# Inverse sums as eight rows by one transpose, spread over the partitions by on-chip transfers

## The edit

The sums and inverses are laid out by head and then tile. One transpose turns the 128 x 8 inverses into eight rows of 128 in bank 5, ahead of the transposes of the second head. ScalarE copies the rows to `inv_rows`, now ahead of the evictions of the third to fifth group of transposed probabilities. The SyncE queue issues eight transfers for each pair, from one row of `inv_rows` to 64 partitions of `inv_wide` each, after the last multiplication has read `inv_wide`. The multiplication waits for all eight. GpSimd's repetition and the four transposes are gone, and the odd projection waits for the even one's reader in place of the copy.

```diff
@@ -127,9 +127,9 @@
         neg = [sb(f"neg{i}", [P, CAUSAL]) for i in range(2)]
         low = [sb(f"low{i}", [P, NT]) for i in range(2)]
         prob = [sb(f"prob{i}", [P, CAUSAL]) for i in range(2)]
-        total = sb("total", [P, NT, 2])
-        inv = sb("inv", [P, NT, 2])
-        inv_cols = sb("inv_cols", [P, NT, 2, HD])
+        total = sb("total", [P, 2, NT])
+        inv = sb("inv", [P, 2, NT])
+        inv_rows = sb("inv_rows", [2 * NT, P])
         probT = sb("probT", [P, 5, T])
         with nc.sbuf_tensor("room", [P, 4 * D], F32) as room:
             pass
@@ -233,7 +233,7 @@
         v_read = sem("v_read")
         qk_mm = sem("qk_mm")
         qk_ready = sem("qk_ready")
-        cols_ready = sem("cols_ready")
+        inv_spread = sem("inv_spread")
         y_mm = sem("y_mm")
         y_ready = sem("y_ready")
         score_mm = sem("score_mm")
@@ -340,6 +340,15 @@
             for dst, src in LOAD_REST:
                 sp.dma_start(dst, src).then_inc(load_rest, 16)
             sp.sem_inc(res_free, 1)
+            for p in range(PAIRS_ALL):
+                sp.wait_ge(ib_read, p + 1)
+                if p:
+                    sp.wait_ge(y_ready, p)
+                for h in range(2):
+                    for t in range(NT):
+                        row = inv_rows[h * NT + t:h * NT + t + 1, :].unsqueeze(1).to_broadcast([1, HD, P])
+                        sp.dma_start(inv_wide[h * HD:(h + 1) * HD, tok(t)].unsqueeze(1), row)\
+                            .then_inc(inv_spread, 16)
             with sp.Fori(0, B) as b:
                 sp.wait_ge(res_ready, 1)
                 sp.sem_inc(res_ready, -1)
@@ -404,14 +413,6 @@
                     nc.gpsimd.memset(work[:, WOFF[t]:WOFF[t] + PADS], PAD)
                     last = nc.gpsimd.tensor_copy(work_row(t), F_all[:, b * CAUSAL + QOFF[t]:b * CAUSAL + QOFF[t] + W[t]])
                 last.then_inc(filled, 1)
-
-            def repeat_inverse(p):
-
-                pool.wait_ge(inv_ready, p + 1)
-                if p:
-                    pool.wait_ge(ib_mm, p)
-                nc.gpsimd.tensor_copy(inv_cols[:, :, :, :], inv[:, :, :].unsqueeze(3).to_broadcast([P, NT, 2, HD]))\
-                    .then_inc(cols_ready, 1)
 
             def split_qk(j):
                 i, part = (j // 2) % 2, j % 2
@@ -502,8 +503,6 @@
             fill_work(1)
             for g in range(HEADS):
                 b, n = divmod(g, H)
-                if g % 2 == 0:
-                    repeat_inverse(g // 2)
                 if part_of(g) < PARTS:
                     split_qk(part_of(g))
                     if g % 2 and (part_of(g) + 1) // 2 < PAIRS:
@@ -642,7 +641,7 @@
                 for h, t in tiles_:
                     act.wait_ge(neg_ready, negs(p, h, t))
                     activation(tile(prob[h], t), tile(neg[h], t), ACT.Exp, scale=-1.0, bias=low[h][:, t:t + 1],
-                               accum_out=total[:, t, h:h + 1]).then_inc(exp_done, 1)
+                               accum_out=total[:, h, t:t + 1]).then_inc(exp_done, 1)
 
             def probT_evac(p, m):
                 act.wait_ge(tr_mm, 5 * p + m + 1)
@@ -651,8 +650,8 @@
             def inv_evac(p):
                 act.wait_ge(ib_mm, p + 1)
                 if p:
-                    act.wait_ge(y_ready, p)
-                copy(inv_wide[:, :], bank[7][:, :]).then_inc(ib_read, 1)
+                    act.wait_ge(inv_spread, 16 * 2 * NT * p)
+                copy(inv_rows[:, :], bank[5][0:2 * NT, 0:P]).then_inc(ib_read, 1)
 
             def v_evac(j, bank_):
                 act.wait_ge(v_mm, j + 1)
@@ -709,9 +708,9 @@
                 probT_evac(p, 1)
                 if part_of(2 * p) < PARTS:
                     qk_part(part_of(2 * p))
+                inv_evac(p)
                 probT_evac(p, 2)
                 probT_evac(p, 3)
-                inv_evac(p)
                 probT_evac(p, 4)
                 if p + 1 < PAIRS_ALL:
                     exps(p + 1, *ORDER[0:4])
@@ -827,6 +826,7 @@
 
                 half = p // 4
                 pe.wait_ge(v_read, NT * (half + 1))
+                pe.wait_ge(ib_read, p + 1)
                 for k, m in ((0, 3), (1, 4), (3, 4), (2, 5)):
                     pe.wait_ge(tr_read, 5 * p + m)
                     for h in range(2):
@@ -877,16 +877,12 @@
                 transposed(0, bank[3], 2, 0)
                 transposed(1, bank[3], 2, T // 2).then_inc(tr_mm, 1)
 
-            def spread_inverse(p):
-                pe.wait_ge(cols_ready, p + 1)
-                if part_of(2 * p) < PARTS:
-                    pe.wait_ge(qk_read, part_of(2 * p) + 1)
-                else:
-                    pe.wait_ge(v_read, GROUPS)
-                for t in range(NT):
-                    ins = nc.tensor.transpose(bank[7][:, tok(t)], inv_cols[:, t, :, :].rearrange("p h d -> p (h d)"),
-                                              ident[:, :])
-                ins.then_inc(ib_mm, 1)
+            def inverse_rows(p):
+                pe.wait_ge(inv_ready, p + 1)
+                if p:
+                    pe.wait_ge(ib_read, p)
+                nc.tensor.transpose(bank[5][0:2 * NT, 0:P], inv[:, :, :].rearrange("p h t -> p (h t)"), ident[:, :])\
+                    .then_inc(ib_mm, 1)
 
             def probT_cols(k, h):
 
@@ -1057,10 +1053,10 @@
                     if p:
                         pe.wait_ge(v_read, min(p + NT, GROUPS))
                     project(part_of(2 * p))
+                inverse_rows(p)
                 transpose_probs(p, 1)
                 if ahead:
                     scores(p + 1, 1)
-                spread_inverse(p)
                 transpose_rest(p)
                 if n == 0 and b:
                     attention_rows(b - 1)
@@ -1069,7 +1065,7 @@
                     side_step(n)
                 values(p)
                 if part_of(2 * p + 1) < PARTS:
-                    pe.wait_ge(ib_read, p + 1)
+                    pe.wait_ge(qk_read, part_of(2 * p) + 1)
                     project(part_of(2 * p + 1))
                 if ahead:
                     scores(p + 1, 2)
@@ -1269,7 +1265,7 @@
             def scale_values(p):
 
                 dve.wait_ge(y_mm, p + 1)
-                dve.wait_ge(ib_read, p + 1)
+                dve.wait_ge(inv_spread, 16 * 2 * NT * (p + 1))
                 v.tensor_tensor(y, bank[5][:, :], inv_wide[:, :], ALU.mult).then_inc(y_ready, 1)
 
             def attention_add(b):
```

## What the kernel has to compute

```python
att = jnp.einsum('bhqd,bhkd->bhqk', q, k) * (1.0 / math.sqrt(hd))
...
att = att - FF[:, None]
...
att = jnp.where(keep[:, None], att, neg_inf)
y = jax.nn.softmax(att, axis=-1) @ v
y = y.transpose(0, 2, 1, 3).reshape(B, T, H * hd)
y = y @ W_proj.T + b_proj
```

## Where the time went without the edit

| what | before |
|---|---|
| time, median of 3 runs | 613.66 us (611.33 to 616.42) |
| the profiled execution | 610.71 us, its span 609.0 us, granted clock 0.977 |
| busy: TensorE / its weight loads / VectorE / ScalarE / GpSimd | 554.3 / 372.4 / 459.6 / 356.0 / 232.9 us |
| stretch 180 to 262 us: TensorE / VectorE / ScalarE busy | 81.37 / 71.08 / 68.20 of 82.00 us, granted clock 1.00 |
| stretch 380 to 462 us (last batch): the same | 68.84 / 49.02 / 49.29 of 82.00 us, granted clock 0.94 |
| ScalarE's copy of bank 7 to `inv_wide`, x32 | 0.586 us each |
| DMA over the span | 7.56 MB, 4424 packets, mean 12 GB/s |

### One profiled run, no edit

The page is one execution under the profiler, slowest core; times in us unless marked ns, Lnnn a source line. Parts: engine busy times, 40 slices in busy tenths (PEclk is TensorE's granted clock), DMA queues, the critical chain, the costliest instruction groups (busy, mean ns, idle before and its releaser), DMA issues. The chain is left out here.

```text
span 609.0 us, 11010 instructions
## 1 busy us (share of the span) xinstructions
PE 554.3 (91%) x3320; PEld 372.4 (61%) x3320; DVE 459.6 (75%) x1651; ACT 356.0 (58%) x916; POOL 232.9 (38%) x341
## 2 busy tenths in 40 slices
PE   3899569999999999999999998978969999999994
PEld 0556346666666666656666665645545787777673
DVE  3799989999589999589999546666745838577642
ACT  1464468888888888788888787666742031310201
POOL 2357556554544344544344535333520210202100
PEclk9899969999999999999999999999989999999998
DMA  8100000000000000000000000000000000000000
GB/s 303 83 1 2 2 0 2 2 2 1 2 2 2 2 1 1 1 2 1 2 1 1 2 2 0 1 2 0 2 1 1 1 1 17 2 1 17 1 17 17
DMA packets 4424, 7.56 MB, mean 12 GB/s; under 512 B 601, under 2 KB 3193, under 8 KB 4114
## 3 DMA queue, kind: packets, MB, share of 16 engines
q1 hardware_dynamic: 4370, 6.90, 3.3%
HBM read 5.85 MB, written 1.05 MB: 11 GB/s over the span
## 5 line engine op out<-in xcount | busy, mean ns | idle before, releaser
L644 ACT ACTIVATE prob<-neg,low 128x384 f32<-128x384 f32 (+3 forms) x256 | 140.8, 555 | 26.8 <-DVE low L1260 26.8
L857 PE MATMUL bank<-ident,prob 128*128 128x128 f32 x640 | 88.5, 279 | 16.8 <-DVE low L1260 8.9
L1218 DVE MATCH_REPLACE8 work<-best,work 128x131 f32<-128x131 f32 (+1 forms) x208 | 97.6, 481 | 0.0
L857 PEld LDWEIGHTS bank<-ident,prob 128*128 128x128 f32 x640 | 76.3, 144 | 28.9 <-DVE side_mark L1412 11.2
L649 ACT COPY probT<-bank 128x512 f32<-128x512 f32 x160 | 87.4, 587 | 9.8 <-PE bank L857 9.8
L1210 DVE MAX8 best<-work 128x8 f32<-128x131 f32 (+1 forms) x208 | 89.0, 485 | 4.8 <-POOL work L405 4.5
L388 POOL TENSOR_TENSOR qkl<-qk,qkh 128x512 fp32r<-128x512 f32 x64 | 82.6, 1291 | 11.6 <-POOLq L358 11.4
L419 POOL CAST qkh<-qk 128x512 fp32r<-128x512 f32 x64 | 39.2, 613 | 110.7 <-ACT qk L604 110.7
L834 PE MATMUL bank<-probT,VP 128*64 128x128 f32 (+3 forms) x512 | 76.0, 439 | 0.0
L1260 DVE CUSTOM_DVE_ANT_0 neg<-bank,room 128x512 f32<-128x512 f32 (+3 forms) x128 | 55.8, 483 | 20.5 <-PE bank L822 20.5
L1260 DVE CUSTOM_DVE_ANT_0 neg<-bank,bias 128x512 f32<-128x512 f32 (+3 forms) x128 | 55.6, 482 | 11.5 <-PE bank L822 9.8
(11 more groups left out here) (203 smaller groups left out, 1100.0 us busy)
## 6 DMA issues: line engine op xcount, KB each, us to landing
w<-in_w SPq DMA_DIRECT2D x1, 2048.0 KB
x<-in_x SPq DMA_DIRECT2D x4, 256.0 KB, 6.1
w_in<-in_w_in SPq DMA_DIRECT2D x1, 1024.0 KB, 5.5
out<-bias SPq DMA_DIRECT2D x4, 256.0 KB, 2.3
w_proj<-in_w_proj SPq DMA_DIRECT2D x1, 512.0 KB
w_in<-in_w_v SPq DMA_DIRECT2D x1, 512.0 KB
w<-in_w SPq DMA_DIRECT2D x1, 256.0 KB
xwq<-in_xwq SPq DMA_DIRECT2D x1, 64.0 KB
```

The source lines that it names most:

```text
L644: activation(tile(prob[h], t), tile(neg[h], t), ACT.Exp, scale=-1.0, bias=low[h][:, t:t + 1], accum_out=total[:, t, h:h + 1]).then_inc(exp ...
L857: ins = nc.tensor.transpose(to[:, first + (t - k) * P:first + (t - k + 1) * P], prob[h][:, QOFF[t] + k * P:QOFF[t] + (k + 1) * P], ident[: ...
L1218: v.match_replace(row, best[:, t, :], row, MARK).then_inc(pick_own[t], 1)
```

## Timing with the edit

Slower: a run takes 37.7% more time than it did.

| what | before | after |
|---|---|---|
| time, median of 4 runs each | 612.63 us (611.33 to 616.42) | 844.56 us (841.51 to 848.03) |
| ratio after to before, 95% interval | | 1.377 (1.370 to 1.385) |
| span of the profiled execution | 609.0 us | 839.8 us |
| granted clock of TensorE, mean | 0.977 | 0.847 |

The kernel became 38% slower: 231.9 us, or 7.2 us for each of the 32 pairs.

The account below looks back on a forecast made before the run. The prediction took TensorE and VectorE to bound the kernel together where the change acts. It summed 32 pairs at about 0.5 us each to 16 us, so 613.7 becomes 629 us, range 608 to 652.

Parts of the forecast that it names:

- The transfers end the pair's loop, and VectorE's order carries the delay into the next reciprocal: In each pair, the multiplication waits for the last landing; VectorE's next work starts about 0.5 us later, delaying the next reciprocal.
- A landing takes 2.3 us, so the last row lands 2.3 us behind its issue: End of the eight transfers: a landing taken as 2.3 us, so the last row lands near 218.3 in the pair shown.
- Eight issues take 3.2 us, at 0.4 each: SyncE queue in each pair: eight issues take 2.7 to 4.6 us, 3.2 at 0.4 each.
- Reciprocal to first issue takes 0.9 us: Ahead of the transfers: small transpose and small copy with hand-overs take about 0.9 us, an estimate; first issue near 212.8.
- These three terms together: Chain from reciprocal to multiplication: 0.9 us to the first issue, 3.2 for eight issues, 2.3 for the landing.
- The transpose in its new place holds TensorE some 0.7 us for the reciprocal and eats the saving: Ahead of the second head's transposes: the inverse transpose holds them some 0.7 us, eating TensorE's saving in such pairs.
- In pairs without pruning the delay is alike or larger: Pairs without pruning: the multiplication comes sooner behind the inverses, so the delay is alike or larger than about 0.5 us.
- About 0.5 us a pair, 16 us in all: Sum over the kernel: 32 pairs, each about 0.5 us later, make 16 us, so 613.7 becomes 629 us.

## Afterwards

### Why the prediction was wrong in size

The change made the kernel 38% slower, 844.6 us against 612.6, where slower was forecast, but 629 us with an upper bound of 652. **The main cause is the path that the inverses now take over the transfers: consecutive transfers read neighbouring rows, each 64 times, and drain one behind the other (with 64 source rows for each transfer in their place, 161 of the 232 us went), and eight issues come before the last landing (with one transfer for the eight, the other 71 went).** VectorE waits 216.1 us ahead of its 32 multiplications for the transfers; before, it waited 17.5 us there, for TensorE.

- *The transfers end the pair's loop, and VectorE's order carries the delay into the next reciprocal.* Right. With transfers for the first pair alone the kernel took 620.5 us, and with one transfer for each pair from 128 partitions 612.7 us, the old time.
- *A landing takes 2.3 us, so the last row lands 2.3 us behind its issue.* This is the step that failed and cost most. The 2.3 us were measured on transfers of 256 KB from 128 partitions to HBM. A transfer of 32 KB that reads one row 64 times landed after 4.7 us, and its packets of 512 B took 0.174 us each. With 64 source partitions and all else alike the packets took 0.034 us, a landing 1.9 us, and the kernel 683.3 us. With the same rows in another order, 0 to 3 and 4 to 7 in turn, a landing took 2.8 us and the kernel 707.6 us; with the rows laid four partitions apart and the old order it took 707.7 us. So 137 of the 232 us go with neighbouring rows read one after the other, and another 24 with reading one row at all, each with all that the shorter waits bring along. Between the profiled executions with rows in turn and with 64 source rows lie 28 us, and some 7 of them fall behind the last multiplication, where the program is the same: that part took 154.5 us at a granted clock of 0.93, then 147.3 at 0.99.
- *Eight issues take 3.2 us, at 0.4 each.* Mis-sized: they took 6.05 us in the median pair, and 4.95, some 0.6 each, with rows 0 to 3 and 4 to 7 in turn or with 64 source rows. The last 71 us, from 683.3 to 612.7, go when one transfer replaces the eight. The issues then fall from 4.95 to 0.47 us while the landing grows from 1.9 to 2.3, so it is the issues that became shorter; that run also has packets of 2 KB, whose part was not tested apart.
- *Reciprocal to first issue takes 0.9 us.* The small steps themselves were sized well: 0.65 us in the median pair with one transfer. In the changed kernel it was 3.0 us in the median pair. What failed is that the wait's effect on TensorE was put at nothing. While the engines wait, the granted clock falls to 0.50 (1.2 GHz), and TensorE comes late to the inverse transpose: in one pair it is 7.62 us from the multiplication to that transpose, against 5.96 in a pair with one transfer. That is 1.7 of the 7.7 us by which these two pairs differ; the other 6.0 lie between the transpose and the multiplication. The prediction had the clock nowhere.
- *These three terms together.* From the reciprocal to the multiplication the forecast has 6.4 us; in one pair of the changed kernel it was 13.7: 3.3 for 0.9, 6.0 for 3.2, and 4.4 for 2.3.
- *The transpose in its new place holds TensorE some 0.7 us for the reciprocal and eats the saving.* Right where the transfers are out of the way: with none behind pair 0, it waited 18.9 us in 21 waits, 0.9 on average, and putting it and its copy back took the kernel from 620.5 to 611.7 us. In the changed kernel itself TensorE comes late, and only three such waits are left, 1.9 us in all.
- *In pairs without pruning the delay is alike or larger.* Not in the last batch, which has no pruning: a pair grew there by 5.7 us on average, and by 7.4 where pairs prune.
- *About 0.5 us a pair, 16 us in all.* It was 7.2 a pair. (613.7 and 16 make 629.7, where the forecast says 629.)

### What to carry to other kernels

Price a spread by transfers from the rows that it reads: a duration from a transfer that reads 128 partitions says nothing of one that reads a single row 64 times. Where such transfers are needed, let consecutive ones read rows that are not neighbours, as 0 to 3 and 4 to 7 in turn here; that was a swap of two loops and 137 us. Count the issues as serial time ahead of the last landing, and add to a wait that stops TensorE for several microseconds the work behind it at the lower clock.

### What the runs showed of the hardware

- Transfers that each read one partition's row 64 times, from neighbouring rows one after the other, made packets of 512 B take 0.174 us on average; with rows 0 to 3 and 4 to 7 in turn it was 0.118, and 0.034 from 64 partitions. The landing was 4.7, 2.8 and 1.9 us. Rows 0 to 3 and 4 to 7 in turn were as good (2.8 us) as eight rows four partitions apart.
- The Trainium skill, DMA: Bandwidth & Descriptors, section Why small descriptors are slow (HBM only), says that transfers within SBUF don't suffer from small packets. The traces agree only in part: the same 8.4 MB took 557 us of the DMA engines' time in packets of 512 B from 64 partitions (879 less 322), and 354 us in packets of 2 KB from 128 (676 less 322), completion packets included, which are eight times as many in the first case. The slow reads of one row are another matter, as their packets have 512 B too.
- Back to back, eight issues on the SyncE queue took 6.05 us in the median pair with neighbouring rows, and 4.95 with rows 0 to 3 and 4 to 7 in turn or from 64 source rows; one issue of eight times the bytes took 0.465 us (median).
- While TensorE was idle for 4.9 us and more, its granted clock fell from 1.00 to 0.50, and after such a wait it worked at 0.50 for about 4 us.
